# Eight-bit steps left in the low halves of words, maxima turned by TensorE, later loads of the FFN vectors, and new order tables

### What is the reference?

```python
x = x + L0_xattn(layernorm(x), ctx)          # fp8 product
x = x + L0_ffn(layernorm(x))                 # 64 experts, 4 for each token
x = x + mha(layernorm(x), ctx, ctx)          # second layer: 16 heads, causal
x = x + L1_ffn(layernorm(x))

def rms_norm(x):   return x * rsqrt(mean(x * x) + 1e-5)
def act_quant(x):
    scale = 127.0 / clip(max(abs(x)), 1e-5)
    return clip(round(x * scale), -128.0, 127.0) / scale
def bitlinear158(x, w, b):
    return act_quant(rms_norm(x)) @ ternary(w).T + b
def L1_ffn(x):
    h = gelu(silu(bitlinear158(x, w1, b1)))   # 256 -> 1024
    h = layer_norm(h, ln_g, ln_b)
    return bitlinear158(h, w2, b2)            # 1024 -> 256
```

### What was edited?

1. Rounding adds `STEP_ROUND`, which is `INT_ROUND + 0x4300`. The low 16 bits of each float32 word then hold 0x4300 plus the step. TensorE turns these low halves (read as bf16, every second element), and ScalarE's copy out of PSUM reads them as int16 and subtracts 0x4300 through its bias. The second VectorE pass of both quantizations goes. With it goes the tile `h2q`, so batch 1 has a buffer of its own for the inner activations.
2. `shift` on VectorE ends after the bf16 part and the rest. TensorE turns the 128x32 tile, ScalarE copies the 32x128 result into the first 32 rows of the operand, whose other rows GpSimd has zeroed once.
3. The loads of `b1`, gain, bias and `b2` start after batch 0 has been combined; VectorE and GpSimd wait for them later than before.
4. All places in `AT` are new; batch 0's first ones are shown.

```diff
+STEP_CODE = 0x4300
+STEP_ROUND = INT_ROUND + STEP_CODE
...
-        "scores": [8, 9, 10, 16, 17, 18, 20, 22, 27, 31, 39, 40],
-        "turned": [19, 23, 38, 41, 45, 53, 57, 59, 62, 69, 73, 76],
+        "scores": [4, 5, 6, 11, 13, 21, 23, 29, 30, 33, 39, 41],
+        "turned": [40, 49, 53, 53, 67, 70, 75, 81, 82, 83, 88, 101],
...
+        "m_turn": [16, 63],
+        "m_copy": [31, 50],
...
-LAST = 326
+LAST = 372
...
-        hbs = [w.rearrange("p (j n) -> p j n", j=TPB) for w in (w1f, w1f, w1f, yg)]
-        sqj = w2f[:, 0:INNER]
-        h2q = w2f[:, INNER:2 * INNER].bitcast(BF16)
+        hbs = [w.rearrange("p (j n) -> p j n", j=TPB) for w in (w1f, w2f, w1f, yg)]
+        sqj = w1m[:, INNER:2 * INNER]
...
             sp.wait_ge(sem("flag_seen"), 1)
+            sp.wait_ge(sem("combined"), TPB)
...
             gather(0)
-            pool.wait_ge(sem("ffn_loaded"), 16 * 4)
             gather(1)
             for b in range(2, BATCH):
                 gather(b)
                 combine(b)
+            pool.wait_ge(sem("ffn_loaded"), 16 * 4)
...
+            def turn_shift(b, qt):
+                u = (0, 4)[qt]
+                pe.wait_ge(sem("shift_split"), b * TPB + qt + 1)
+                if b * U + u >= 2:
+                    pe.wait_ge(sem("exp_done"), b * U + u - 1)
+                pe.transpose(bf(bank[2][0:2 * HEADS, 0:P // 2]), ms[:, qt, :], ident_b[:]) \
+                    .then_inc(sem("shift_turned"), 1)
...
+            def codes(ap):
+                return ap.bitcast(BF16).rearrange("p (n w) -> p n w", w=2)[:, :, 0]
...
-                                       h2q[:, j * INNER + k * P:j * INNER + (k + 1) * P], ident_b[:])
+                                       codes(hbs[c][:, j, k * P:(k + 1) * P]), ident_b[:])
...
+            def copy_shift(b, qt):
+                act.wait_ge(sem("shift_turned"), b * TPB + qt + 1)
+                if b == 0:
+                    act.wait_ge(sem("values_made"), VALUES_MADE)
+                if b >= 1:
+                    act.wait_ge(sem("sT_ready"), U * (b - 1) + LAST_OF[qt])
+                act.copy(shift_b[0:2 * HEADS, qt, :], bf(bank[2][0:2 * HEADS, 0:P // 2])).then_inc(sem("shift_ready"), 1)
...
-                    act.copy(h2qT[:, j * INNER:(j + 1) * INNER], bf(bank[7][:, :])) \
+                    act.activation(h2qT[:, j * INNER:(j + 1) * INNER], bank[7][:, :].bitcast(I16), ACT.Copy,
+                                   bias=-float(STEP_CODE)) \
...
                 then(dve.tensor_copy(ms[:, qt, 0:HEADS], m))
-                then(dve.tensor_tensor(ms[:, qt, HEADS:2 * HEADS], m, ms[:, qt, 0:HEADS], ALU.subtract))
-                then(dve.transpose(msT[:, qt, :], ms[:, qt, :]))
...
-                dve.tensor_tensor(shift_b[:, qt, :].rearrange("p (g q) -> p g q", g=4),
-                                  msT[:, qt, :].unsqueeze(1).to_broadcast([P, 4, 32]),
-                                  own_block.unsqueeze(2).to_broadcast([P, 4, 32]), ALU.mult) \
-                    .then_inc(sem("shift_ready"), 1)
+                dve.tensor_tensor(ms[:, qt, HEADS:2 * HEADS], m, ms[:, qt, 0:HEADS], ALU.subtract) \
+                    .then_inc(sem("shift_split"), 1)
...
-                                            xsc[:, 3, j:j + 1], INT_ROUND, ALU.mult, ALU.add)
-                then(ins)
-                cols = slice(lo * D, hi * D)
-                dve.tensor_scalar(x3q[:, cols], x3n[:, cols], INT_ROUND, 127.0, ALU.subtract, ALU.min) \
-                    .then_inc(sem("x3q_ready"), 1)
+                                            xsc[:, 3, j:j + 1], STEP_ROUND, ALU.mult, ALU.add)
+                ins.then_inc(sem("x3q_ready"), 1)
...
-                for j in range(lo, hi):
-                    dve.wait_ge(sem("h_steps"), c * TPB + j + 1)
-                    dve.tensor_scalar(h2q[:, j * INNER:(j + 1) * INNER], hb[:, j, :], INT_ROUND, 127.0,
-                                      ALU.subtract, ALU.min).then_inc(sem("h2q_ready"), 1)
...
-            dve.wait_ge(sem("ffn_loaded"), 16 * 4)
             for b, t in clock():
```

More of the change, by code:

```diff
@@ L16 @@
 I32 = mybir.dt.int32
+I16 = mybir.dt.int16
 U32 = mybir.dt.uint32
@@ L50 @@
 VCOLS = 32
-VALUES_MADE = 2 + BATCH + P // HEADS + 3 + 2 * BATCH
+VALUES_MADE = 2 + BATCH + P // HEADS + 1 + 2 * BATCH
 LATE_LOADS = 4
@@ L77 @@
     {
-        "scores": [8, 9, 10, 16, 17, 18, 20, 22, 27, 31, 39, 40],
-        "turned": [19, 23, 38, 41, 45, 53, 57, 59, 62, 69, 73, 76],
[L80 to L112, removed]
-    },
-    {
[L115 to L149, removed]
-    },
@@ L188 @@
-    {
[L189 to L206, removed]
-        "h_norm": [],
[L208 to L223, removed]
@@ new lines @@
+        "scores": [4, 5, 6, 11, 13, 21, 23, 29, 30, 33, 39, 41],
+        "turned": [40, 49, 53, 53, 67, 70, 75, 81, 82, 83, 88, 101],
+        "weigh": [59, 64, 73, 74, 83, 87, 93, 98, 98, 100, 104, 109],
+        "o_turn": [81, 112],
+        "q_turn": [None, 8],
+        "x3_turn": [125],
+        "up": [126, 132],
+        "h_turn": [176, 183],
+        "down": [184, 184],
+        "exps": [38, 42, 43, 48, 54, 57, 58, 62, 66, 68, 71, 79],
+        "o_copy": [55, 80],
+        "q_root": [1],
@@ new lines @@
+        "q_part": [9, 18, 19],
+        "q_copy": [None, 22],
+        "x3_root": [92],
+        "x3_copy": [107],
+        "acts": [119],
+        "h_root": [127],
+        "h_norm": [157],
+        "h_sq": [178],
+        "h_copy": [198, 202],
+        "largest": [10, 12, 15, 21, 28, 35, 37, 44, 45, 52, 54, 61],
+        "shift": [26, 69],
+        "o_add": [86, 129],
+        "q_combine": [0],
+        "q_norm": [2],
+        "q_rest": [3, 7],
+        "x3_stats": [129],
+        "x3_quant": [130],
@@ new lines @@
+        "inner": [134, 136],
+        "h_stats": [156],
+        "h_rstd": [175],
+        "h_largest": [192],
+        "h_quant": [197],
+        "finish": [215],
+        "m_turn": [16, 63],
+        "m_copy": [31, 50],
+    },
+    {
+        "scores": [56, 60, 76, 80, 85, 90, 94, 96, 105, 110, 111, 124],
+        "turned": [114, 119, 120, 122, 139, 143, 148, 148, 155, 159, 162, 165],
+        "weigh": [121, 139, 142, 142, 150, 152, 157, 168, 171, 171, 174, 175],
+        "o_turn": [147, 180],
+        "q_turn": [32, 46],
+        "x3_turn": [203],
+        "up": [206, 214],
+        "h_turn": [270, 282],
+        "down": [277, 288],
+        "exps": [91, 99, 106, 116, 142, 145, 153, 154, 165, 172, 172, 179],
+        "o_copy": [123, 190],
+        "q_root": [20],
+        "q_part": [24, 25, 34],
+        "q_copy": [37, 47],
+        "x3_root": [204],
+        "x3_copy": [213],
+        "acts": [220],
+        "h_root": [231],
+        "h_norm": [234],
+        "h_sq": [258],
+        "h_copy": [268, 278],
+        "largest": [72, 76, 84, 97, 99, 103, 108, 117, 120, 126, 128, 130],
+        "shift": [98, 133],
+        "o_add": [169, 208],
+        "q_combine": [14],
+        "q_norm": [17],
+        "q_rest": [27, 36],
+        "x3_stats": [210],
+        "x3_quant": [215],
+        "inner": [216, 217],
+        "h_stats": [235],
+        "h_rstd": [250],
+        "h_largest": [263],
+        "h_quant": [266],
+        "finish": [292],
+        "m_turn": [102, 129],
+        "m_copy": [89, 118],
+    },
@@ new lines @@
+    {
+        "scores": [135, 137, 141, 144, 149, 151, 160, 161, 163, 164, 173, 182],
+        "turned": [173, 177, 183, 189, 199, 204, 225, 226, 230, 236, 242, 247],
+        "weigh": [186, 191, 204, 210, 225, 228, 236, 238, 243, 252, 252, 255],
+        "o_turn": [223, 272],
+        "q_turn": [115, 146],
+        "x3_turn": [291],
+        "up": [293, 297],
+        "h_turn": [352, 355],
+        "down": [353, 357],
+        "exps": [196, 205, 209, 212, 215, 216, 221, 222, 237, 240, 251, 257],
+        "o_copy": [219, 267],
+        "q_root": [51],
+        "q_part": [58, 65, 78],
+        "q_copy": [100, 151],
+        "x3_root": [276],
+        "x3_copy": [283],
+        "acts": [299],
+        "h_root": [309],
+        "h_norm": [323],
+        "h_sq": [334],
+        "h_copy": [345, 347],
+        "largest": [137, 138, 140, 158, 180, 185, 187, 188, 195, 198, 207, 208],
+        "shift": [170, 211],
+        "o_add": [229, 273],
+        "q_combine": [77],
+        "q_norm": [82],
+        "q_rest": [95, 102],
+        "x3_stats": [287],
+        "x3_quant": [290],
+        "inner": [295, 298],
+        "h_stats": [311],
+        "h_rstd": [316],
+        "h_largest": [318],
+        "h_quant": [321],
+        "finish": [334],
+        "m_turn": [167, 193],
+        "m_copy": [181, 211],
+    },
@@ new lines @@
+    {
+        "scores": [218, 220, 224, 224, 239, 241, 244, 246, 248, 254, 259, 269],
+        "turned": [249, 256, 263, 275, 284, 291, 303, 305, 307, 327, 329, 331],
+        "weigh": [279, 280, 285, 289, 302, 304, 328, 332, 335, 337, 342, 343],
+        "o_turn": [300, 351],
+        "q_turn": [194, 227],
+        "x3_turn": [336, 358],
+        "up": [339, 359],
```

(78 more changed lines are left out.)

### What does the profiler show before the change?

One profiled execution on the slowest core, in us unless ns is written; L12 is line 12 of the kernel. 1 busy time (PEld: TensorE's weight loads), 2 busy tenths in 40 slices (PEclk: granted clock), 3 DMA queues, 4 the chain that ended last, 5 costly groups with the idle time before them and its releaser, 6 DMA issues. The chain is left out here.

```text
span 437.0 us, 7684 instructions
## 1 busy us (share of the span) xinstructions
PE 254.5 (58%) x2548; PEld 202.9 (46%) x2548; DVE 308.1 (71%) x810; ACT 193.1 (44%) x404; POOL 158.3 (36%) x179
## 2 busy tenths in 40 slices
PE   0124234400988999979606559566767787475404
PEld 0013123300877899968405448445545665253202
DVE  3678899730233455598448974999997899899883
ACT  1223311130433445633512337358766873774662
POOL 2222176775000903497274597900400040040000
PEclk9999999999989999998955688789999898977655
DMA  8999999222999468433552212000000000000000
GB/s 251 386 336 272 309 317 302 98 103 102 286 298 273 143 199 266 131 111 108 165 168 74 61 38 74 24 2 1 2 0 26 1 1 2 25 1 1 24 1 24
DMA packets 43878, 54.70 MB, mean 125 GB/s; under 512 B 3776, under 2 KB 40896, under 8 KB 43840
## 3 DMA queue, kind: packets, MB, share of 16 engines
q1 hardware_dynamic: 40768, 45.82, 35.4%
q0 software_dynamic: 3072, 8.39, 6.0%
HBM read 36.37 MB, written 17.83 MB: 124 GB/s over the span
## 5 line engine op out<-in xcount | busy, mean ns | idle before, releaser
L847 PE MATMUL bank<-xeT,arena 128*96 128x96 f32 x512 | 57.6, 258 | 0.1
L1536 DVE TENSOR_TENSOR hTe<-sg,bank 96x96 f32<-96x96 f32 x64 | 15.9, 249 | 55.3 <-PE bank L857 37.8
L847 PEld LDWEIGHTS bank<-xeT,arena 128*96 128x96 f32 x512 | 52.3, 175 | 0.5 <-ACT xeT L1167 0.4
L674 POOL DMA_INDIRECT arena<-expert_rows,slot x32 | 32.5, 1017 | 27.0 <-issue 17.5
L857 PE MATMUL bank<-arena,hTe 96*96 96x256 f32 x128 | 39.9, 395 | 3.5 <-DVE ye L1545 3.5
L1002 PE MATMUL bank<-arena 96*128 96x128 bf16 x192 | 35.6, 238 | 8.9 <-DVE arena L1735 5.2
L1167 ACT COPY xeT<-bank 128x192 f32<-128x192 f32 x64 | 20.4, 318 | 46.1 <-PE bank L837 45.9
L597 POOL DMA_INDIRECT slot_rows<-x1n,slot x32 | 31.6, 986 | 19.4 <-issue 16.2
L985 PE MATMUL bank<-arena 96*128 96x128 bf16 (+1 forms) x128 | 27.4, 284 | 18.3 <-DVE snm L1721 13.2
L837 PE MATMUL bank<-ident_f,xe 96*128 96x96 f32 x128 | 22.5, 261 | 25.3 <-DMA xe<-slot_rows 25.3
L1004 PE MATMUL bank<-arena 128*128 128x128 bf16 x192 | 35.6, 237 | 0.0
(11 more groups left out here) (246 smaller groups left out, 706.5 us busy)
## 6 DMA issues: line engine op xcount, KB each, us to landing
arena<-in_L_ffn_gate_up_proj SPq DMA_DIRECT2D x6, 1536.0 KB, 17.6
slot_rows<-zero SPq DMA_DIRECT2D x4, 1536.0 KB, 13.5
xe<-slot_rows SPq DMA_DIRECT2D x64, 96.0 KB, 2.9
expert_rows<-ye SPq DMA_DIRECT2D x64, 96.0 KB, 2.2
arena<-in_L_ffn_down_proj SPq DMA_DIRECT2D x6, 768.0 KB, 17.4
arena<-in_L_ffn_gate_up_proj SPq DMA_DIRECT2D x4, 768.0 KB, 5.8
arena<-in_ctx SPq DMA_DIRECT2D x2, 1024.0 KB, 7.9
arena<-in_L_ffn_w SPq DMA_DIRECT2D x4, 512.0 KB, 5.3
```

The costliest lines, as they stand in the source:

```text
L674: pool.indirect_dma_start(out=yg[:, n * D:(n + 1) * D], out_offset=None, in_=ys[0:MAIN, :], in_offset=at[k], bounds_check=MAIN - 1, oob_is ...
L847: ins = pe.matmul(bank[2 + u % 2][0:INTER, half * SLOTS:(half + 1) * SLOTS], arena[:, bass.ds(e * EW + (2 * k + half) * INTER, INTER)], xe ...
```

### How long did it take before?

| what | value |
|---|---|
| time, median of 3 runs (lowest to highest) | 438.01 us (436.7 to 440.0) |
| the profiled execution | 439.07 us, span 437.0 us |
| TensorE matmul / weight load busy | 254.5 us (58%) / 202.9 us (46%) |
| VectorE busy | 308.1 us (71%) |
| ScalarE busy | 193.1 us (44%) |
| GpSimd busy | 158.3 us (36%) |
| granted TensorE clock, mean of the span | 0.885 of full speed |

### What was predicted before the run?

The prediction took VectorE to set the pace from about 225 us. Of about 15 us removed, with 2 to 3 us coming back and some becoming waits, it kept 8 to 9: 438 less 8.5 is 429.5 us, range 421 to 438.

### What happened to the run time?

New time over old: 0.9548, so faster.

The changed kernel takes 418.43 us (median; 416.3 to 419.7) against 437.64 us before: a ratio of 0.9548 with a 95% interval of 0.9491 to 0.9606. It is 19.2 us faster. The forecast was 8.5 us faster, and its range ended at 421.

What follows compares the result with a forecast made beforehand.

Steps and rivals of the forecast that it cites:

- Work taken from VectorE is worth nearly its length: VectorE, 350 to 380 us: busy 28.3 of 30 us, so removed work there should save nearly its own time.
- 8 to 9 of the 15 us: Gain kept from four groups of VectorE work removed after 225 us: spreading product, two clipping passes, block transpose.
- waits on ScalarE: Some of the 15 us taken off VectorE was to become waiting on ScalarE's long chain of activations; not sized separately.
- way to the other side: Batch 0's attention: later exponentials double VectorE's 6.5 us wait, giving 444 us; slower by over 1% had chance 0.10.
- product of 2.25 us: One VectorE spreading product of the maxima, 6.5 us of TensorE waiting behind it; all such products 6.5 us, to be removed.
- The later loads are even: Loads moved later meet batch 1's gathers rather than batch 0's; taken as no gain or loss.
- The last pass of 0.69 us comes off the end directly: Last batch's inner tiles, each quantized by itself: removing the clipping pass saves its full 0.69 us at the end.
- The added turns and copies: Eight TensorE turns and eight ScalarE copies: 1 us per path, mostly hidden, so 2 to 3 us come back.

### Why the prediction had the sign right and the cause wrong

**The main cause is the new order of work, not the removed instructions.** With the new order tables alone, every instruction of before kept, the kernel took 425.6 us: 12 of the 19.2 us. The changed code in the old order gained nothing (437.2 us). With the order and the start of the changed kernel, but the second quantization pass and the spreading of the maxima put back on VectorE, it had a ratio of 0.9558 to before; the whole change has 0.9548. Of the other 7 us the traces put about 3 us down to the removed work and 3.8 us to an earlier end of the experts. So the forecast of a faster kernel came true through something that it had no term for, and that part of it was luck.

**How the order does it.** In the old order VectorE's work between SBUF tiles lay beside GpSimd's arithmetic and was held until GpSimd's instruction ended: six subtractions of 128x512 took 1.35 us each in place of 0.69, and two instructions on one number per partition 1.84 us in place of 0.16. Of the time that VectorE was busy beside GpSimd's arithmetic, from the first combine of expert rows to the last tile's attention, instructions with two SBUF inputs had 18.4 of 32.0 us; with the same code in the new order they had 3.6 of 25.9 us, and reductions, which kept their usual 0.69 us (scores) and 1.21 us, had 14.4. Between the same two instants VectorE was busy 152.1 us before and 137.2 us in the new order, and 176.9 us became 162.9 us. Cutting GpSimd's arithmetic to a sixteenth, in the old order, so that most of its sums are left out, gave nearly the same: 135.2 us busy, 159.7 us, 421.5 us for the whole kernel. The Trainium skill, "SBUF — State Buffer", section "Who interferes with whom", has the rule: a VectorE instruction with two SBUF inputs contends with a GpSimd instruction that reads SBUF, one in a two-port mode contends with GpSimd, and a reduction never does on this chip. The trace agrees, with 1.84 us in place of 0.16 for an instruction with two SBUF inputs and 0.69 us as ever for a reduction.

**"Work taken from VectorE is worth nearly its length" is the step that failed.** The forecast kept 8 to 9 of the 15 us that it took off VectorE; that term measured about 3 us. In the new order VectorE is short of full. From batch 1's combine to the last tile's attention it was busy 124.0 us with both pieces put back and 114.5 us without them, and this part took 146.5 and 143.4 us: 9.5 us less work gave 3.1 us. The old code in the new order, with 124.5 us busy and 146.1 us, says the same. The forecast expected the rest to turn into waits on ScalarE. It turned into waits on TensorE: from the first combine on, VectorE waited 14.0 us for TensorE with the pieces put back and 19.0 us without, and 2.7 and 3.4 us for ScalarE. For the kernel as it stood the rule may hold: with GpSimd's arithmetic cut, 16.9 us less busy time gave 17.2 us. But GpSimd's own results come sooner there as well, so this is not shown for VectorE's work alone.

**The order tables had no term.** The forecast met them only as its way to the other side: TensorE runs batch 0's scores first, exponentials start about 5 us later, and VectorE's wait for the attention doubles. The exponentials did start later, at 252.76 in place of 248.36 us though the first combine was 6.4 us earlier. But VectorE's wait just ahead of the attention fell from 6.54 to 0.15 us, since the order puts the scores of the next batch there; with the smaller waits between those, 4.7 us are left. The product of 2.25 us that the forecast quoted already showed the missing term. Of its eight, five took 0.29 us; the other three, here with GpSimd's instruction beside each, did not.

```profile
257.64 2.25 DVE L1735 TENSOR_TENSOR arena<-arena 128x128 bf16<-128x128 bf16 x1
...
282.61 1.04 DVE L1735 TENSOR_TENSOR arena<-arena 128x128 bf16<-128x128 bf16 x1
...
353.10 1.73 DVE L1735 TENSOR_TENSOR arena<-arena 128x128 bf16<-128x128 bf16 x1
```
```profile
257.41 2.34 POOL L699 TENSOR_TENSOR arena<-arena 128x1024 f32<-128x1024 f32 x1
...
282.23 1.27 POOL L704 TENSOR_TENSOR x<-x,arena 128x512 f32<-128x512 f32 x1
...
352.65 2.02 POOL L712 TENSOR_TENSOR arena<-arena 128x1024 f32<-128x1024 f32 x1
```

Each of the three starts after GpSimd's and ends some 0.15 us behind it. The forecast priced the product as work to be removed; most of its length was a hold that an order can remove.

**"The later loads are even" was right.** From the last copy of the experts' results to the first combine, the three kernels that load the FFN's vectors early took 11.1 to 12.0 us, the five that load them late 8.7 to 8.9 us. But VectorE's wait for batch 1's rows grew from 0.3 to 3.6 us, and from the same copy to batch 1's combine it is 27.7 to 28.7 us with early loads and 27.7 to 28.3 us with late ones. What stays of the shorter start is that the experts end 3.8 us earlier (207.4 in place of 211.2 us), which the forecast did not have either; the last section has a likely cause.

**"The last pass of 0.69 us comes off the end directly"** is not shown. After the last tile's attention the kernel took 37.4 us before and 38.8 us after the change, but with other work in it. With the second pass alone put back it took 39.6 us, with both pieces 38.8 us.

**The added turns and copies** cost little once they had places of their own: a copy takes 0.25 us. Placed directly ahead of their use in the old order they held TensorE for 19.4 us, and the changed code gained nothing. So a new step needs its own place in the order; whether earlier places in the old order would have done was not tried.

What stays open: VectorE's longest waits in the changed kernel are for TensorE's scores (9.5 us) and its first FFN product (6.7 us), but what limits the new order was not tried.

### What carries over to other kernels?

Before pricing an instruction by its mean, look at its shortest and its longest: where the same shape takes 0.29 and 2.25 us, look for what runs beside the long ones. Where VectorE and GpSimd share a stage, lay VectorE's reductions beside GpSimd's arithmetic, and its work with two SBUF inputs elsewhere. When a kernel is cut into stages for comparison, check that a wait did not just move across the cut, as the one for the gathered rows did here. A new order of work is a change with a price of its own; if it is left out of the sum, the sum is for another kernel.

### What did the hardware show that was not expected?

GpSimd's memsets hold VectorE, too, and for more than one of them. Before, at 190.4 us, during the experts (VectorE, then GpSimd):

```profile
190.43 4.17 DVE L1583 TENSOR_SCALAR arena<-arena,wscale 128x1024 f32<-128x1024 f32 x1
```
```profile
190.41 0.09 POOL L626 MEMSET arena<- 128x4 bf16 x1
190.44 3.60 POOL L628 MEMSET arena<- 128x1024 f32 x4
```

and after the change, where the memset ahead of the four is longer:

```profile
191.56 0.83 DVE L1614 TENSOR_SCALAR arena<-arena,wscale 128x1024 f32<-128x1024 f32 x1
...
192.84 0.99 DVE L1617 TENSOR_SCALAR arena<-arena 128x1024 f32<-128x1024 f32 x1
```
```profile
191.54 0.30 POOL L635 MEMSET arena<- 128x256 bf16 x1
191.79 5.80 POOL L637 MEMSET arena<- 128x1024 f32 x4
```

The hold of 4.17 us is in all four profiles with the memset of 0.09 us and in none of the four with that of 0.30 us. Counted from the start of that memset, the last copy of the experts' results ends 19.4 to 21.6 us later with the short one and 15.9 to 17.7 us later with the long one. Part of this is TensorE's clock: from 190 to 206 us the kernel before was granted 0.89 and the old code in the new order 0.79 of full speed, so some of the stretch ran at the lower of the two levels (1.2 GHz), while the other six were at 1.00. Those six alone have 19.4 us against 15.9 to 17.7. The kernels with the spreading put back and with both pieces put back have the same GpSimd work but for the long memset ahead, and 19.4 against 15.9 us. So one short memset made longer is the likely cause of most of the 3.8 us by which the experts end earlier; no run changed it alone. The Trainium skill, "SBUF — State Buffer", section "Who interferes with whom", says that whoever issues first has the shared ports for the whole instruction. That agrees with the rows on who was first, GpSimd by 0.02 us; the hold across four instructions goes beyond it.
